# ScalarE's order within a step: the copy of the transposed chunk ahead of the exponential

### What is the reference?

```python
xn = _layernorm(x, axis=-1)
s = _L0_attn_ref(xn, W_Q, W_K, W_V, W_O)        # causal softmax attention, all 16 heads
g = _silu(_L0_ffn_ref(xn, gate_w, gate_b, w1, b1, w2, b2))
x = x + s * g
# in _L0_attn_ref
masked = jnp.where(causal, scores, jnp.float32(-MASK_VAL))
attn = jax.nn.softmax(masked / np.float32(np.sqrt(D_HEAD)), axis=-1)
z = jnp.einsum('bacC,baCh->bach', attn, v)
```

### What does the change do?

In every step the block in which ScalarE copies the transposed chunk of the tile of two steps ago now stands before the exponential of the step's own tile. Nothing else is moved; the other engines' programs are as they were.

```diff
--- before.py
+++ after.py
@@ -828,12 +828,12 @@
                                        ACT.Copy).then_inc(misc_done[bank], 1)
 
                 for s in range(ITEMS):
-                    if kind != "end":
-                        exponentials(s)
                     if s < 2 and kind != "first":
                         chunk(p - 1, ITEMS - 2 + s)
                     if s >= 2 and kind != "end":
                         chunk(p, s - 2)
+                    if kind != "end":
+                        exponentials(s)
                     if s == 0 and kind != "first":
                         widen(p - 1, 1, 1)
                     if s == GATE_STEP and kind == "first":
```

### Where does the old version spend its time?

The page is one execution under the profiler, slowest core; times in us unless marked ns, Lnnn a source line. Parts: engine busy times, 40 slices in busy tenths (PEclk is TensorE's granted clock), DMA queues, the critical chain, the costliest instruction groups (busy, mean ns, idle before and its releaser), DMA issues.

```text
span 696.7 us, 15188 instructions
## 1 busy us (share of the span) xinstructions
PE 630.2 (90%) x4888; PEld 407.9 (59%) x4888; DVE 443.5 (64%) x834; ACT 435.8 (63%) x1032; POOL 100.1 (14%) x113
## 2 busy tenths in 40 slices
PE   3688998299999999999999999999999999998980
PEld 1555565155667756666667756666667756575540
DVE  7589574165756758475756758475756758466783
ACT  3365664256587656866587656866587756877540
POOL 2001777200000000000000000000000000017773
PEclk9699999589999999999999999999999999999995
DMA  3604140545650577145750477145750477126223
GB/s 98 205 1 99 38 119 16 149 102 172 169 177 18 129 217 212 60 115 149 191 174 18 125 231 197 57 121 145 191 172 21 124 230 189 45 82 180 52 54 83
DMA packets 66068, 85.82 MB, mean 123 GB/s; under 512 B 10280, under 2 KB 31164, under 8 KB 66032
## 3 DMA queue, kind: packets, MB, share of 16 engines
q1 hardware_dynamic: 62960, 80.84, 42.3%
q0 software_dynamic: 3072, 4.52, 2.6%
HBM read 53.54 MB, written 8.39 MB: 89 GB/s over the span
## 4 chain that ended last, share of the span: by engine, by line
PE 69%; POOL 12%; DVE 8%; issue 6%; DMA 2%; ACT 2%; POOLq 1%; SPq 0%; DVEq 0%; ACTq 0%
PE ps_t L612 14%; PE ps_m L661 14%; PE ps_s L597 8%; PE ps_s L598 7%; POOL slots_dram L521 6%; PE ps_m L680 5%; PE ps_m L693 5%; PE ps_m L554 4%; POOL w_sb L530 4%; PE ps_m L669 3%; PE ps_m L686 3%; PE ps_m L558 2%; POOL b_sb L530 2%; DVE row_min L1026 2%; PE ps_s L600 2%
## 5 line engine op out<-in xcount | busy, mean ns | idle before, releaser
L766 ACT ACTIVATE probs<-ps_s,row_min 128x128 f32<-128x128 f32 (+7 forms) x256 | 190.0, 742 | 221.0 <-DVE row_min L1026 218.7
L1026 DVE TENSOR_REDUCE row_min<-ps_s 128x1 f32<-128x128 f32 (+7 forms) x256 | 190.9, 754 | 58.8 <-PE ps_s L600 55.4
L612 PE MATMUL ps_t<-ident,probs 128*128 128x128 f32 x1152 | 177.9, 279 | 8.6 <-DVE probsT L1041 5.7
L612 PEld LDWEIGHTS ps_t<-ident,probs 128*128 128x128 f32 x1152 | 124.5, 142 | 32.0 <-issue 8.8
L597 PE MATMUL ps_s<-q_hl,k_hh 128*128 128x512 f16 (+3 forms) x384 | 127.7, 333 | 13.0 <-ACT probs L766 8.7
L661 PE MATMUL ps_m<-probsT,v_sb 128*64 128x512 f32 (+3 forms) x768 | 130.9, 490 | 0.3 <-ACT probsT L785 0.3
L598 PE MATMUL ps_s<-q_hl,k_ll 128*128 128x512 f16 (+3 forms) x384 | 121.8, 330 | 0.0
L785 ACT ACTIVATE probsT<-ps_t 128x128 f32<-128x128 f32 (+3 forms) x256 | 110.8, 433 | 2.6 <-PE ps_t L612 1.8
L530 POOL DMA_INDIRECT w_sb<-results_dram,from_slot x36 | 36.2, 1004 | 507.6 <-DMA results_dram<-y_sb 496.9
L661 PEld LDWEIGHTS ps_m<-probsT,v_sb 128*64 128x64 f32 x768 | 52.8, 137 | 77.6 <-issue 68.1
L1041 DVE COPY probsT<-ps_t 128x512 f32<-128x512 f32 x128 | 87.4, 683 | 6.2 <-PE ps_t L612 6.0
(11 more groups left out here) (94 smaller groups left out, 585.2 us busy)
## 6 DMA issues: line engine op xcount, KB each, us to landing
w_sb<-w_in SPq DMA_DIRECT2D x32, 512.0 KB, 3.7
w_sb<-w_in SPq DMA_DIRECT2D x64, 256.0 KB, 2.9
q_hl<-parts SPq DMA_DIRECT2D x64, 128.0 KB
k_hh<-parts SPq DMA_DIRECT2D x64, 128.0 KB
k_ll<-parts SPq DMA_DIRECT2D x64, 128.0 KB
b_sb<-b_in SPq DMA_DIRECT2D x64, 128.0 KB, 3.7
slots_dram<-w_sb SPq DMA_DIRECT2D x4, 512.0 KB, 4.1
tok<-slots_dram SPq DMA_DIRECT2D x32, 64.0 KB, 2.0
```

The lines of the kernel that those rows point to most:

```text
L612: last = pe.transpose(ps_t[n % 2][:, P * (j % GRP):P * (j % GRP) + P], probs[:, t % SLOTS, P * j:P * j + P], ident[:, :])
L766: act.activation(probs[:, t % SLOTS, 0:n], ps_s[t % 2][:, 0:n], ACT.Exp, bias=row_min[:, t % 4:t % 4 + 1], scale=-1.0, accum_out=row_sum[: ...
L1026: dve.tensor_reduce(row_min[:, t % 4:t % 4 + 1], ps_s[t % 2][:, 0:P * (i + 1)], AX_X, ALU.min).then_inc(min_ready, 1)
```

### How fast was the old version?

| | before |
|---|---|
| time, median of 3 runs | 698.06 us |
| span of the profiled execution | 696.7 us |
| TensorE (PE) busy | 630.2 us, 90% |
| VectorE (DVE) busy | 443.5 us, 64% |
| ScalarE (ACT) busy | 435.8 us, 63% |
| GpSimd (POOL) busy | 100.1 us, 14% |
| idle ahead of the exponentials (L766) | 221.0 us, 218.7 of it until DVE's row extremum (L1026) |
| chain that ended last | PE 69%, POOL 12%, DVE 8%, issue 6%, DMA 2%, ACT 2% |

### Did it help?

About level: a run takes 0.36% more time than it did.

The changed kernel took 700.13 us (median of 5 runs, 698.69 to 702.26) against 698.06 us before (5 runs, 696.98 to 699.08). The ratio is 1.0036, with an interval of 1.0019 to 1.0054: about 1.3 to 3.8 us slower. The profiled executions had spans of 696.7 us before and 698.4 us after.

A forecast was written before the change was run, and what follows sets the result against it. TensorE was taken to bound the kernel where the change acts; 2.4 us at the turn in pairs 1 to 6, about 0.65 in pair 7 and some tenths summed to +3 us. Predicted: 700.8 us, range 698.4 to 703.2.

The forecast's parts named there:

- The turn from 1,024 to 128 columns: Step 17, pairs 1 to 6: exponential of tile 17 waits for tile 15's copy; TensorE stands still about 0.4 us each, 2.4 us.
- 0.65 us more for the turn in pair 7: Pair 7, whose steps 16 to 18 have no other uses: the same sum for the turn gives about 0.65 us.
- Other steps have long uses between an exponential and the scores that need it: Steps away from the turn: the later exponential is covered; only some tenths counted for places not found.
- An earlier copy can bring nothing, since no wait of TensorE is left to remove: Middle pairs: TensorE busy 74.00 of 74.00 us, so no gain from the earlier copy; a later exponential can open a wait.
- its other side: Copy fills ScalarE idle time, rounded Q and K earlier, pair 0 1.5 us sooner, smaller stall: 696.5 us; over 0.2% faster, chance 0.12.
- Nothing counted for pair 0: Pair 0: TensorE's 12.0 us wait at pair 1's start hides small shifts; routing runs mostly on VectorE; nothing counted.
- the sum of +3 us: Whole kernel: the turn in pairs 1 to 6, the turn in pair 7 and some tenths elsewhere make it +3 us slower.
- +0.4 and some tenths: Per pair: about 0.4 us TensorE standstill at the turn; some tenths in the whole sum for places not found.
- the terms 2.4, 0.65 and some tenths: Turn in pairs 1 to 6 2.4 us, turn in pair 7 about 0.65 us, some tenths for places not found.

### Why was the prediction right, and where it was not?

A pair of heads takes 32 steps; step s has the scores and the exponential of tile s and the transposes and the copy of tile s - 2. The main cause of the slower time is that in three places of every middle pair (steps 0 and 1, step 3, step 17) the exponential now stands behind a copy that has to wait for TensorE, and in step 3 its table load does too, while TensorE soon needs that exponential. Each middle pair takes 79.01 us instead of 78.28; five such periods in the profiled executions lose 3.48 us. With the old order put back in just these places, and the new one kept in all other steps, the kernel took 694.6 us and a middle pair 77.75.

- **The turn from 1,024 to 128 columns: right.** The forecast was that the exponential of tile 17 would slip from 316.92 us to behind the copy of tile 15 and hold the scores of tile 19 back by 0.4 us in each of pairs 1 to 6, since all eight transposes of tile 15 come first. Putting the old order back in step 17 took 0.39 us from each middle pair, and the new order in step 17 alone added 0.39 and made the kernel 0.42% slower (0.28 to 0.57%). The 0.08 us counted for signalling was 0.06 in that last kernel: the exponential's sum was read at 318.43 and the scores started at 318.49. Its pair 1 took 0.36 us more between the P times V blocks of steps 15 and 23 (14.37 instead of 14.01), which fits, though three kernels with one and the same program in pair 1 differ there by 0.46 (14.09 to 14.55).
- **0.65 us more for the turn in pair 7: wrong.** It isn't on the path. The last expert result is stored from 622.05 us on in the kernel before, and the chain that ended last leaves TensorE there for the GpSimd gathers; tile 16 of pair 7 comes at 635.2. From the first block of P times V in pair 7 to the expert results' store it is 29.18 us before and 29.19 after.
- **"Other steps have long uses between an exponential and the scores that need it": wrong, and the dearest miss.** It leaves out the table load, which was in none of my terms. Before, the load stood right behind the GELUs and ended 0.41 us before the row extremum that the exponential waits for; the copy of tile 1, now between the GELUs and the exponential, waits 1.3 us for TensorE and takes the load with it. With the old order in step 3 alone a middle pair took 0.55 us less, and with the full change and one small exponential behind the GELUs likewise (78.47 instead of 79.01 us; 698.05 us in all). Missed as well: steps 0 and 1, a second turn from 1,024 to 128 columns at the border of two pairs, cost another 0.33 us. No kernel undid them alone, but with the old order in steps 0, 1, 3 and 17 the part of the period from step 23 to the next step 2, which has only steps 0 and 1 of these, fell from 30.70 to 30.37 us, and with step 3 or step 17 alone put back it stayed at 30.70.
- **"An earlier copy can bring nothing, since no wait of TensorE is left to remove": wrong.** Busy for 74.00 of 74.00 us hid such waits. Five transposes took 0.92 us at 298.09 in the kernel before and 0.77 us in the changed one, and TensorE's waits for the copy of its transposes, 7.2 us of weight loads and 1.8 us of matmuls, are gone. With the old order back in the losing steps a middle pair took 0.53 us less than before the change: 0.19 at those transposes and 0.20 at those of tile 30 are such waits, and 0.16 come at the scores of tile 8, since VectorE can take up the rounded parts of Q 0.28 us sooner. That last gain is the one that the forecast named on its other side (the copy in idle time, the rounded parts some tenths earlier); it is real, but smaller than the losses. The Trainium skill, page "Perfetto Trace Analysis", section "Identifying the Most-Contended Engine", says that TensorE's matmul busy share is no good measure of how near it is to its limit. By that rule 74.00 of 74.00 need not mean that nothing is left, and the trace agrees: 0.53 us were.
- **Nothing counted for pair 0: the routing gained 0.5 us.** The forecast held that the wait for the expert layers' data at the start of pair 1 hides small shifts of pair 0, and that the routing runs mostly on VectorE. With the new order in pair 0 alone the scatter of tokens started 39.6 us after VectorE took up the logits, instead of 40.2. What makes it earlier wasn't traced, and whether it reaches the end stays open: that kernel took 697.79 us, with an interval of the ratio of 0.9990 to 1.0009.

So the direction was right, and so was the turn as one of the causes. That the sum of +3 us came out near is luck, for its terms cancel: in a middle pair +0.39 (step 17), +0.55 (step 3), about +0.33 (steps 0 and 1) and -0.53 (the copy's earlier end) make +0.74, against 0.73 measured, where I had +0.4 and some tenths. (The point of 700.8 us is +2.7, a little less than the terms 2.4, 0.65 and some tenths give.) The five periods lose 3.48 us, and if the routing's gain reaches the end, that makes +3.0; the medians show +2.1 (1.3 to 3.8).

Pair 1, which has no GELUs, can't be settled as a whole. From TensorE's second wait for expert data to the block of P times V in pair 2 it is 61.34 us before and 61.33 after, but that isn't a cancelling of the order's effects: three kernels whose programs are the same in this pair (the changed one, the one with the old order in step 3 of pairs 2 to 6, and the one with the added exponential) took 61.33, 61.40 and 60.55 us. TensorE's granted clock was 0.50 in the first microseconds of that stretch and rose to 1.00 between 143 and 144 us before (the wait ended at 138.46) and between 140 and 141 us in the changed kernel (136.15), so the two stretches don't have the same clock. From the P times V block of step 15 to that block of pair 2, with the clock at 1.00 in both, it is 44.64 us before and 45.10 after; the three kernels named have 44.86 to 45.32 there.

The spans of the two profiled executions differ by only 1.7 us, and that can be added up from stretches. The logits took 4.83 us before and 3.76 us after, at a granted clock of 0.50 and 1.00 in that stretch (24 to 30 us), 1.1 us that the order has no part in, since the programs are the same up to there. From the first scatter to the end of the second wait for expert data it is 72.0 us before and 71.3 after; it was 71.2 to 72.0 in the six kernels of the experiments, whatever their order. After the store of the last expert result begins the spans have 74.65 and 75.18 us left, nearly all of it GpSimd's gathers. So 3.48 - 0.52 (routing) - 1.09 (logits) - 0.70 (scatter to wait) + 0.53 (the end) = 1.70. This says where the difference stands, not what caused the 0.70 and the 0.53.

### What carries over to other kernels?

When an instruction is moved ahead of another on an in-order engine, ask not only whether its input is there in the usual step, but in the steps where sizes turn (a wide tile's work beside a narrow one's), and whether a table load or another hidden cost sits behind it. An order may be right in most steps and wrong in a few: here the new order gains 0.53 us a pair and loses 1.26 in four of its 32 steps. Here one small exponential right behind the last GELU pulled the table load forward and kept it hidden, though a waiting copy stood in between: 0.55 us a pair.

### What did the runs show of the hardware?

- Switching ScalarE from GELU to the exponential took 1.31 us from the end of the last GELU to the start of the next function (281.67 to 282.98), 1.28 of it the load. In the changed kernel a copy ran between the GELUs and that load without a load of its own.
- TensorE's granted clock between 24 and 30 us had a mean of 0.50 (the level of 1.2 GHz) in some executions and of up to 1.00 (2.4 GHz) in others, of kernels with the same work up to there: 0.50 in the kernel before, where 32 matmuls of 64 columns took 4.83 us, 1.00 in the changed one, where they took 3.76. In the three stretches before, TensorE had been busy for 0.99 of 3 us (before) and 2.26 of 3 (after) from 15 to 18 us, for 1.95 and 1.93 from 18 to 21, and for 2.60 and 2.62 from 21 to 24. Why it fell in one and not in the other wasn't tried.
- At the start of pair 1 TensorE stood idle for 12.0 us (before) and 12.6 us (after). Its granted clock was 0.50 (the level of 1.2 GHz) from 126 to 140 us in both, through the end of that wait and behind it, and rose to 1.00 (2.4 GHz) between 143 and 144 us before and between 140 and 141 us after. TensorE had been at work since a second, short wait ended at 138.46 and at 136.15.
